# Moving ticks of a background stream between the stages of a graph network kernel, and an ELU split between two engines

**Profiler page.** How to read it: one execution, slowest core, us unless ns; L and a number is a source line. 1 busy time by engine, 2 the same in 40 slices (tenths; PEclk the granted TensorE clock), 3 DMA queues, 4 the chain that set the end, 5 groups by cost and what they waited for, 6 DMA issues and landing times. The chain is left out here.

```text
span 4051.5 us, 53955 instructions
## 1 busy us (share of the span) xinstructions
PE 3145.7 (78%) x14556; PEld 1876.2 (46%) x14556; DVE 2938.6 (73%) x9351; ACT 2540.5 (63%) x5183; POOL 2507.0 (62%) x2398
## 2 busy tenths in 40 slices
PE   4788887668999987788749997777878787878730
PEld 1455554334555564455524443454444454455420
DVE  6777777966776776787764445888888888888850
ACT  1577776698777755677724444577767766667510
POOL 2687652287676685677633313676676667667676
PEclk9899998889999997899879998899999989988865
DMA  2233344334454452223413332333343333334321
GB/s 79 68 112 106 107 121 169 116 102 147 149 160 141 145 178 78 56 60 105 143 61 108 110 97 80 111 115 118 110 125 109 111 117 113 107 112 125 96 78 41
DMA packets 277343, 444.18 MB, mean 110 GB/s; under 512 B 68133, under 2 KB 105175, under 8 KB 276786
## 3 DMA queue, kind: packets, MB, share of 16 engines
q1 hardware_dynamic: 204850, 321.10, 23.4%
q0 software_dynamic: 72192, 119.64, 11.7%
HBM read 222.39 MB, written 219.37 MB: 109 GB/s over the span
## 5 line engine op out<-in xcount | busy, mean ns | idle before, releaser
L2270 POOL DMA_INDIRECT hop_V<-hop_table,g_row x980 | 996.7, 1017 | 435.1 <-issue 291.2
L1509 POOL DMA_INDIRECT layer_V<-table,g_row x294 | 299.0, 1017 | 138.6 <-issue 84.3
L1805 POOL DMA_INDIRECT gcn_V<-table,g_row x294 | 302.9, 1030 | 119.3 <-issue 97.4
L2318 DVE TENSOR_TENSOR_SCAN hop_agg<-g_follows,hop_agg,hop_ps 128x512 f32<-128x512 uint8 x250 | 317.9, 1272 | 46.7 <-PE hop_ps L2293 46.6
L2331 DVE SCALAR_TENSOR_TENSOR hop_rows<-hop_ps,g_mix,YT 128x128 f32<-128x128 f32 x1000 | 278.5, 343 | 80.4 <-PE hop_ps L2293 79.8
L643 ACT ACTIVATE all_A_xn<-all_A_x,all_L_nm,all_L_rs 128x128 f32<-128x128 f32 x492 | 202.0, 482 | 143.4 <-DVE all_L_nm L734 143.4
L2293 PE MATMUL hop_ps<-w_ident,hop_V 128*128 128x128 f32 x1000 | 173.6, 304 | 131.7 <-DMA hop_V<-hop_table,g_row 130.9
L2293 PE MATMUL hop_ps<-w_ident,hop_agg 128*128 128x128 f32 x1000 | 179.2, 310 | 67.5 <-DVE hop_agg L2318 67.1
L643 ACT ACTIVATE all_D_xn<-all_C_out,all_L_nm,all_L_rs 128x128 f32<-128x128 f32 x492 | 201.3, 482 | 23.4 <-DVE all_L_nm L734 23.4
L2293 PEld LDWEIGHTS hop_ps<-w_ident,hop_V 128*128 128x128 f32 x1000 | 126.7, 154 | 188.7 <-DMA hop_V<-hop_table,g_row 172.3
L643 ACT ACTIVATE all_E_o<-all_D_out,all_L_nm,all_L_rs 128x128 f32<-128x128 f32 x492 | 201.8, 487 | 6.1 <-DVE all_L_nm L734 6.1
(11 more groups left out here) (550 smaller groups left out, 9668.9 us busy)
## 6 DMA issues: line engine op xcount, KB each, us to landing
hop_table<-hop_rows SPq DMA_DIRECT2D x225, 256.0 KB
layer_mean<-mean SPq DMA_DIRECT2D x100, 256.0 KB, 3.0
all_A_x<-in_x SPq DMA_DIRECT2D x98, 256.0 KB, 2.9
out<-all_E_o SPq DMA_DIRECT2D x98, 256.0 KB
table<-pre_all_tap SPq DMA_DIRECT2D x75, 256.0 KB
table<-layer_em SPq DMA_DIRECT2D x75, 256.0 KB, 2.4
hop_V<-hop_table,g_row POOLq DMA_INDIRECT x980
hop_table<-pre_all_tap SPq DMA_DIRECT2D x50, 256.0 KB
```

The source lines that it names most:

```text
L1509: pool.indirect_dma_start(V[q % LV][:, t * D:(t + 1) * D], None, T[l], bass.IndirectOffsetOnAxis(index[:, k:k + 1], 0), bounds_check=slots ...
L1805: pool.indirect_dma_start(V[q % GV][:, t * HG:(t + 1) * HG], None, T[4 + p], bass.IndirectOffsetOnAxis(g["row"][:, k:k + 1], 0), bounds_ch ...
L2270: pool.indirect_dma_start(V[q % HV][:, t * D:(t + 1) * D], None, table(p), bass.IndirectOffsetOnAxis(g["row"][:, k:k + 1], 0), bounds_chec ...
L2318: steps.mark("run", dve.tensor_tensor_scan(agg[q % HA][:], follows[:, span_of(q % NCH)], bank(q)[:], before, ALU.mult, ALU.add))
```

**Timings so far.**

| what | value |
|---|---|
| time, median of 3 runs | 4052.75 us (4045.76 to 4053.01) |
| the profiled execution | 4053.3 us, its span 4051.5 us |
| busy share of the span, PE / DVE / ACT / POOL | 78% / 73% / 63% / 62% |
| prelude | to about 780 us |
| layer passes | about 780 to 1560 us |
| GCN passes | about 1560 to 2060 us |
| edge pass | about 2060 to 2480 us |
| hop passes | about 2486 to 4051 us, the last 136 us scatters |

**Reference program.**

```python
h = jnp.maximum(_layernorm(x), 0.0); x = x + _L0_gnn_ref(h, ...)   # 4 layers: elu(mean(X[src]) @ Wrel + b + X @ Wroot)
h = jnp.maximum(_layernorm(x), 0.0); x = x + _L1_gnn_ref(h, ...)   # 3 GCN layers of width 32, sigmoids, a linear layer
h = jnp.maximum(_layernorm(x), 0.0); x = x + _L2_gnn_ref(h, ...)   # edge network 256 wide, mean by node, node network
h = jnp.maximum(_layernorm(x), 0.0); x = x + _L3_gnn_ref(h, ...)   # 10 hops: h = segsum((h*norm)[src])*norm*0.9 + 0.1*h0
```

**Patch.** The ticks per stage become 26, 18, 18, 0 and 68. The prelude no longer holds all of the source jobs: their stages C, D and E finish in the layer stage, so the taps are set up by stage. An ELU of the stream was an exponential on ScalarE, `min(e, 1) - 1` and `max(y + b, that)` on VectorE; it becomes an exponential and a rectifier on ScalarE, and `min(e, 1) + relu` on VectorE, with the constant 1 that is then too much taken out of the next layer's bias. The 25th chunk is worked at the 256 columns of its two used tiles in the edge and hop stages. A ring of the layer stage has 3 buffers instead of 4.

```diff
-        if self.with_sources and 0 < j <= SOURCES:
-            eng.wait_ge(self.tap_stored[tap], (32 if tap == "w9" else 16) * j)
+        n = sum(j < k for j in self.tap_ticks[tap])
+        if n and k - LAG[TAPS[tap]] <= SOURCES:
+            eng.wait_ge(self.tap_stored[tap], (32 if tap == "w9" else 16) * n)
...
             add("A_e0", k, "act", 0.7, ("A_l0", k))
-            add("A_m0", k, "dve", 0.43, ("A_e0", k))
-            add("A_h0", k, "dve", 0.75, ("A_m0", k))
+            add("A_r0", k, "act", 0.6, ("A_l0", k))
+            add("A_h0", k, "dve", 0.69, ("A_e0", k), ("A_r0", k))
...
-        step(f"{st}_e{l}", b[st + "_ex"][:], ACT.Exp, (f"{st}_l{l}", 0),
-             bias=w["b_rel"][:, l:l + 1])
+        step(f"{st}_e{l}", b[st + "_ex"][:], ACT.Exp, (f"{st}_l{l}", 0), bias=w["b_up"][:, l:l + 1])
+        step(f"{st}_r{l}", b[st + "_m"][:], ACT.Relu, (f"{st}_l{l}", 0), bias=w["b_up"][:, l:l + 1])
...
-        simple(f"{stage}_m{l}", lambda j: dve.tensor_scalar(m[:], ex[:], 1.0, -1.0, ALU.min, ALU.add),
-               (f"{stage}_e{l}", 0))
-        simple(f"{stage}_h{l}",
-               lambda j: dve.scalar_tensor_tensor(out=to[:], in0=s.ps[stage][:], scalar=w["b_rel"][:, l:l + 1], in1=m[:],
-                                                op0=ALU.add, op1=ALU.max), (f"{stage}_m{l}", 0), *freed)
+        simple(f"{stage}_h{l}", lambda j: dve.scalar_tensor_tensor(out=to[:], in0=ex[:], scalar=1.0, in1=m[:],
+                                                                   op0=ALU.min, op1=ALU.add),
+               (f"{stage}_e{l}", 0), (f"{stage}_r{l}", 0), *freed)
...
+def filled(c):
+
+    return len(tiles_in(c)) * P
...
-SX, SN = 6, 4
+SX, SN = 6, 3
...
-                    pe.matmul(bank(q)[:], w1, rhs(q), start=True, stop=False)
-                    steps.mark(what, pe.matmul(bank(q)[:], w2, YT[:, span_of(q)], start=False, stop=True))
+                    pe.matmul(bank(q)[:, 0:filled(q)], w1, rhs(q)[:, 0:filled(q)], start=True, stop=False)
+                    steps.mark(what, pe.matmul(bank(q)[:, 0:filled(q)], w2, YT[:, span_of(q, 0, filled(q))], start=False,
+                                               stop=True))
...
-TICKS = [32, 20, 15, 1, 62]
+TICKS = [26, 18, 18, 0, 68]
 LENGTHS = [600.0, [160.0, 140.0, 150.0, 150.0, 170.0], [140.0, 140.0, 170.0], 430.0, 140.0]
```

More of the change, by code:

```diff
@@ L62, in load_weights @@
     root, rel = tile("root", [P, LAYERS, D]), tile("rel", [P, LAYERS, D])
-    b_rel = tile("b_rel", [P, LAYERS])
+    b_rel, b_up = tile("b_rel", [P, LAYERS]), tile("b_up", [P, LAYERS])
     w1, wlin = tile("w1", [P, HG]), tile("wlin", [HG, D])
@@ L76, in load_weights @@
     ones, half, ident = tile("ones", [P, 1]), tile("half", [P, 1]), tile("ident", [P, P])
+    minus, bn2s = tile("minus", [P, 1]), tile("bn2s", [P, 1])
     bz = tile("bz", [P, 1])
@@ L131, in _ @@
             pe.matmul(ps[:, 1, 0:1], bd2[:], ones[:], start=True, stop=True)
+            for l in range(1, LAYERS):
+                pe.matmul(ps[:, 1, l + 3:l + 4], root[:, l, :], ones[:], start=True, stop=True)
             for k in range(2):
@@ L142, in _ @@
             dve.memset(half[:], 0.5)
+            dve.memset(minus[:], -1.0)
             dve.memset(wc[:], 0.0)
@@ L148, in _ @@
             dve.tensor_scalar(bn2h[:], raw[:, 3:4], 0.5, None, ALU.add)
+            dve.tensor_scalar(bn2s[:], raw[:, 3:4], -0.5, None, ALU.add)
+            dve.tensor_copy(b_up[:, 0:1], b_rel[:, 0:1])
             dve.wait_ge(folded, 1)
@@ L151, in _ @@
             dve.tensor_tensor(bn1e[:], bn1[:], ps[:, 1, 1:3], ALU.add)
+            dve.tensor_tensor(b_up[:, 1:LAYERS], b_rel[:, 1:LAYERS], ps[:, 1, 4:3 + LAYERS], ALU.subtract)
             dve.wait_ge(summed, 1)
@@ L327, in __init__ @@
         self.parted = ctx.sem(f"{name}_all_parted")
-        self.tap_stored, self.tap = {}, {}
+        self.tap_ticks = {t: [k for k in ticks if 0 <= k - LAG[st] < SOURCES] for t, st in TAPS.items()}
+        self.tap_stored = {t: ctx.sem(f"{name}_all_{t}_stored") for t, ks in self.tap_ticks.items() if ks}
+        self.tap = {k: ctx.enter_context(nc.sbuf_tensor(f"{name}_all_tap{k}", [P, n], F32))
+                    for k, n in ((1, CH), (2, CH), (3, CH), (4, P), (5, P), (6, P), (9, CH)) if self.tap_ticks[f"w{k}"]}
         if self.with_sources:
             self.ps["T"] = ctx.enter_context(nc.psum_tensor(f"{name}_all_psT", [P, CH], F32))
-            self.tap_stored = {t: ctx.sem(f"{name}_all_{t}_stored") for t in TAPS}
-            for k, n in ((1, CH), (2, CH), (3, CH), (4, P), (5, P), (6, P), (9, CH)):
-                self.tap[k] = ctx.enter_context(nc.sbuf_tensor(f"{name}_all_tap{k}", [P, n], F32))
     def active(self, k):
@@ L351, in tap_free @@
     def tap_free(self, eng, tap, k):
-        j = k - LAG[TAPS[tap]]
-        if self.with_sources and 0 < j <= SOURCES:
-            eng.wait_ge(self.tap_stored[tap], (32 if tap == "w9" else 16) * j)
+        n = sum(j < k for j in self.tap_ticks[tap])
+        if n and k - LAG[TAPS[tap]] <= SOURCES:
+            eng.wait_ge(self.tap_stored[tap], (32 if tap == "w9" else 16) * n)
     def finish(self, sp):
@@ L360, in finish @@
         for tap, sem in self.tap_stored.items():
-            sp.wait_ge(sem, (32 if tap == "w9" else 16) * SOURCES)
+            sp.wait_ge(sem, (32 if tap == "w9" else 16) * len(self.tap_ticks[tap]))
     def wait(self, eng, what, k):
@@ L413, in stream_graph @@
             add("A_e1", k, "act", 0.7, ("A_l1", k))
-            add("A_m1", k, "dve", 0.43, ("A_e1", k))
-            add("A_h1", k, "dve", 0.75, ("A_m1", k), ("B_l2", k), ("A_p2", p))
+            add("A_r1", k, "act", 0.6, ("A_l1", k))
+            add("A_h1", k, "dve", 0.69, ("A_e1", k), ("A_r1", k), ("B_l2", k), ("A_p2", p))
             if s.source("A", k):
@@ L422, in stream_graph @@
             add("B_e2", k, "act", 0.7, ("B_l2", k))
-            add("B_m2", k, "dve", 0.43, ("B_e2", k))
-            add("B_h2", k, "dve", 0.75, ("B_m2", k))
+            add("B_r2", k, "act", 0.6, ("B_l2", k))
+            add("B_h2", k, "dve", 0.69, ("B_e2", k), ("B_r2", k))
             if s.source("B", k):
@@ L430, in stream_graph @@
             add("B_e3", k, "act", 0.7, ("B_l3", k))
-            add("B_m3", k, "dve", 0.43, ("B_e3", k))
-            add("B_h3", k, "dve", 0.75, ("B_m3", k), ("B_p3", k))
+            add("B_r3", k, "act", 0.6, ("B_l3", k))
+            add("B_h3", k, "dve", 0.69, ("B_e3", k), ("B_r3", k), ("B_p3", k))
             add("B_tx", k, "pe", 0.5, ("B_h3", k))
@@ L499, in tap @@
         return keep
[L501 to L507, removed]
+    taps = {"A_w0": tap("A", 0, "A_xn", b["A_xn"][:]), "D_w7": tap("D", 7, "D_xn", b["D_xn"][:]),
+            "E_w8": tap("E", 8, "E_xn", b["E_o"][:])}
+    for n, tile in s.tap.items():
+        stage = TAPS[f"w{n}"]
+        taps[f"{stage}_w{n}"] = tap(stage, n, f"{stage}_k{n}", tile[:])
     return {"A_load": load_a, "E_store": store, **taps}
@@ L659, in stream_scalar @@
     sigmoid = {"bias": w["half"][:], "scale": 0.5}
[L660 to L663, removed]
+    if s.with_sources:
+        tap("A", 1, "A_p1", s.ps["T"][:], bias=w["minus"][:])
+        tap("A", 2, "A_p2", s.ps["T"][:], bias=w["minus"][:])
+        tap("B", 3, "B_p3", s.ps["T"][:], bias=w["minus"][:])
+    if 4 in s.tap:
         tap("C", 4, "C_g1", narrow)
@@ L666, in stream_scalar @@
         tap("C", 6, "C_p6", narrow, **sigmoid)
+    if 9 in s.tap:
         tap("E", 9, "E_xn", b["E_o"][:], scale=ALPHA)
@@ L678, in stream_scalar @@
     step("D_rb", b["D_n"][:, 1, :], ACT.Relu, ("D_nb", 0), bias=w["bn1"][:, 1:2])
-    step("D_u", b["D_h"][:], ACT.Identity, ("D_up", 0), bias=w["bn2h"][:])
+    step("D_u", b["D_h"][:], ACT.Identity, ("D_up", 0), bias=w["bn2s"][:])
     return steps
@@ L1965, in edge_graph @@
     for q in range(NCH):
-        due = q * length / NCH
+        due, part = q * length / NCH, filled(q) / CH
         for t in tiles_in(q):
@@ L1971, in edge_graph @@
         g.add("rl", q, "sp", 0.06, due - 5, [("store", q - ER), ("c", q - ER)], 3.0)
[L1972 to L1983, removed]
+        g.add("tv", q, "pe", 0.5 * part, due, [(f"gv{tiles_in(q)[-1]}", q), ("xa", q - 4)])
+        g.add("vT", q, "act", 0.6 * part, due, [("tv", q), ("mb", q - EH)])
+        g.add("ma", q, "pe", 1.75 * part, due, [("vT", q)])
@@ new lines, in edge_graph @@
+        g.add("qa", q, "act", 0.7 * part, due, [("ma", q), ("up", q - EA)])
+        g.add("mb", q, "pe", 1.75 * part, due, [("qa", q)])
+        g.add("qb", q, "act", 0.7 * part, due, [("mb", q)])
+        g.add("mc", q, "pe", 1.75 * part, due, [("qb", q)])
+        g.add("qc", q, "act", 0.7 * part, due, [("mc", q), ("nb", q - EB)])
+        g.add("md", q, "pe", 1.75 * part, due, [("qc", q)])
+        g.add("qd", q, "act", 0.7 * part, due, [("md", q), ("tx", q - EB)])
+        g.add("m3", q, "pe", 1.75 * part, due, [("qd", q)])
@@ L1984, in edge_graph @@
+        g.add("run", q, "dve", 1.27 * part, due, [("m3", q), ("en", q - 1)])
```

(41 more changed lines are left out.)

**Forecast.** The prediction took five stages in sequence, each bound by itself: prelude 75, layers 15 and edge 20 us less, GCN 15 and hops 20 us more. That made 75 us less, 3978 us, range 3920 to 4050.

**Effect.** Change in run time: -0.83%.

| kernel | median, us | lowest to highest, us | ratio to before, 95% interval |
|---|---|---|---|
| before | 4052.75 | 4045.76 to 4053.02 | |
| changed | 4014.91 | 4010.37 to 4026.71 | 0.9917 (0.9903 to 0.9931) |

The kernel became faster by 38 us, in the direction that was forecast, but by half of the 75 us. The profiled execution of the changed kernel has a span of 4010.9 us.

The account below looks back on a forecast made before the run.

Parts of the forecast that it names:

- the 75 us: Whole kernel: the forecast gain, 75 + 15 + 20 us less and 35 us more, giving 3978 us.
- the 75 us from the last 120 us: Prelude: six ticks leave, about 11 us of DVE each, with some 50 us of other work left; 75 us less.
- GpSimd sets the pace, 1.31 us a gather with the issue gap: Hops: GpSimd's gathers pace the stage as measured before the change, at 1.31 us each including the issue gap.
- DVE loses four 0.43 us passes a tick: Hops: VectorE is relieved of four passes of 0.43 us in each stream tick.
- ScalarE 91% busy; the stream, not the gathers, should then end the stage: Hops: 68 ticks of about 19 us fill 1290 of 1425 us on ScalarE, so the stream ends the stage; 20 us more.
- The 16.4 us a tick: Hops: ScalarE's estimated busy time per stream tick before four rectifiers of 0.68 us each are added.
- the forecast of 20 us: Hops: six more ticks make the stage 20 us longer, as the stream rather than the gathers ends it.
- GCN, 15 us more: GCN stage: three more ticks, with GpSimd issuing at its limit and TensorE at 85%, cost 15 us more.
- GpSimd issues at its limit: GCN stage: GpSimd was taken as issuing at its limit, 98 gathers in 130 us; part of the 15 us more.
- Layers, 15 us less: Layers: two fewer ticks give 28 us; last source jobs, taps and ScalarE rectifiers take some back, leaving 15 us less.
- Two ticks at 13 us of TensorE: Layers: two ticks fewer, at an estimated 13 us of TensorE each, were said to give 28 us.
- Edge, 20 us less: Edge stage: TensorE-bound, 387 of 410 us; one tick and half a chunk less give 20 us.

**Why the prediction was wrong.**

The main cause of the gain is the prelude, where six stream ticks left: its length went from 788.3 to 714.8 us, 73.5 us less where 75 had been forecast. That match is luck. The prediction took the 75 us from the last 120 us, behind the sort, with five ticks and VectorE full. There the changed kernel still runs four ticks, and from the end of the sort and the degrees to the next stage it is 115 us instead of 128. The other 60.5 us came earlier: the sort and the degrees, which run beside the stream, are done at 599.8 us instead of 660.3, with 22 ticks beside them instead of 27. And the ticks were worth more than 75 us: with the new ticks and the old ELU the prelude took 697.1 us, 91 less than before. The new ELU, for which the prediction had no term there, took 18 of them back.

The main cause of the shortfall is a cost that the prediction didn't have: the new ELU pass on VectorE takes both of its inputs from SBUF, and a GpSimd gather that starts while it runs is held up for much of what is left of it. When the rectifier's output was put into PSUM instead, with all operations and ticks kept, the kernel took 3958.12 us, 57 less than the changed kernel and less than the forecast of 3978; with the same order of steps and the output back in SBUF it took 4020.96 us. The traces show the mechanism gather by gather: those that start inside the pass take 211 ns more in the changed kernel and 1 ns more with PSUM. The Trainium skill says under "SBUF — State Buffer", section "Who interferes with whom", that "A DVE instruction with two SBUF inputs contends with a GpSimd instruction that reads SBUF". The traces agree: the gather reads its row numbers (`g_row`) from SBUF, and the stream's other passes with one input in PSUM cost gathers 0 to 3 ns.

Step by step:

- "GpSimd sets the pace, 1.31 us a gather with the issue gap": this held, but the price was taken unchanged into the changed kernel. This is the step that failed. A hop gather went from 1.017 to 1.039 us, 21.6 us in 980 gathers, and that is most of the 24.9 us by which the hop stage grew. With the old ELU and the same ticks 18.8 of them went back. The gathers of the GCN stage took 7.8 us more as well; with the rectifier in PSUM they took 9.4 us less than in the changed kernel, and the stage became 9.4 us shorter.
- "DVE loses four 0.43 us passes a tick": true, VectorE's busy time went from 543 to 514 us in 640 us of the hops. But it was read as VectorE's load alone. The first pass that left had held up gathers too (+106 ns for those that started inside it), the last pass that stayed began to. The two passes mattered in another place as well: with the old ELU and the 68 ticks GpSimd's waits from one hop to the next (the turnarounds) took 173 us instead of 127, and the kernel 4034.23 us; why they grow stays open.
- "ScalarE 91% busy; the stream, not the gathers, should then end the stage": wrong. Four rectifiers of 0.69 us were added, but ScalarE is busy 1172 of 1439 us, 81%, which is 17.2 us a tick instead of about 19. The 16.4 us a tick that the sum began with was too high: 444 of 640 us at 23 us a tick is 16.0, and over the whole stage before it was 15.2. GpSimd's gathers, gaps and waits still fill the stage, and of its 24.9 us only 5.8 are a longer wait for the stream's last store (11.9 us instead of 6.1). That the forecast of 20 us came close to the measured 24.9 is chance. With three more ticks in the hops the last store is waited for 30 us.
- GCN, 15 us more: mis-sized; it was 28.8. Taking the three ticks away again gave 17.4 back, and the new ELU alone, with 15 ticks, cost 10.7; with the old ELU the ticks cost 34.6, so the two depend on each other. The ticks run into the mending of runs of equal destinations after the last gather, which lasts 88 us from that gather to the next stage instead of 69. "GpSimd issues at its limit" looked at the passes and not at this tail.
- Layers, 15 us less: it was 6.7. Two ticks at 13 us of TensorE are 26 us and not 28, and even so this term was far too large: with the old ELU the new ticks (and the source jobs' last steps, which moved here) made the stage 4.4 us shorter. The new ELU alone made the layers 8.6 us longer with 20 ticks, but not with 18 (2.3 us shorter, no more than two executions of the same stage differ); that stays open.
- Edge, 20 us less: it was 14.2; TensorE's busy time fell from 387 to 370 us, so this term was mis-sized, not misplaced. What the tick and the narrower last chunk gave of it was not run apart, nor was the ring of 3 buffers.

The sum of the stages misses the forecast by 34 us: GCN 14, layers 8, edge 6, hops 5, prelude 1.5. The hops show so little of the held-up gathers because the forecast had 20 us there for another reason: with the rectifier in PSUM that stage took 1419.1 us, 8.6 less than before.

The two halves of the change need each other. The new ticks with the old ELU and the rest of the change gave 15 us (4034.23 against 4049.5), the new ELU with the old ticks cost 37 (4086.18), both together gained 38. Why the new ELU made the prelude longer, by 26 us with 32 ticks and 18 with 26, is only in small part explained: with the output in PSUM the prelude took 705.9 us, 9 less, but half of that came from the order of the steps alone (710.3 us with the output in SBUF). The rest stays open.

**What to carry to other kernels.**

When work moves between engines, price what the new form of an instruction does to the others, not only its own duration: list where each input lies, and ask who else needs that path. Where GpSimd's gathers set the pace, a VectorE pass of 0.68 us with its second input in PSUM cost them nothing (+1 ns), and with it in SBUF 57 us of the kernel, 63 with the order of the steps kept; ScalarE wrote to PSUM in place in no more time than to SBUF. And where a forecast came true, look whether the time went where it was to go: here the prelude's did not. Add up the pacing engine's time (busy, gaps, each wait) until it fills the stage: then a stage that grows shows at once which term grew.

**What the runs showed of the hardware.**

- The more of a VectorE pass with two SBUF inputs is still to run when a gather starts, the later the gather ends. In the changed kernel 124 hop gathers started inside the ELU pass: the quarter with 0.53 to 0.72 us of it left took 0.43 us more on average, the quarter with 0.1 us or less 0.03 us. VectorE isn't seen to be slowed: the pass takes 684 ns on average there, and 678 ns with PSUM, where it holds up nothing.
- The old first pass, `min` and `add` from SBUF to SBUF in 436 ns, also held up gathers (+106 ns for those that start inside). With neither that pass nor two SBUF inputs in the ELU the mean gather of the hops came from 1017 down to 1005 ns.
- An in-place rectifier from PSUM to PSUM on ScalarE took 664 to 675 ns for 128x512, no more than the 686 to 698 ns to SBUF.
